# TensorE's transposes moved behind the scores of a turn, the last head's transposed chunks copied by ScalarE alone, and a softmax rescale factor in three Vector operations

## The chip, the cores and the metric

The kernel runs on all 8 cores of one Trainium2 chip. Each core works on one half of one of four sequences and no core waits for another. The metric is the device time of one execution, that of the slowest core, in microseconds (us). Each core has TensorE (PE in the profile, its weight loads PEld), VectorE (DVE), ScalarE (ACT), GpSimd (POOL, here only a DMA queue) and SyncE (SP, the other DMA queue). Every engine runs its own list of instructions in order, and semaphores join the lists.

## What is computed

A layer of attention with 16 heads of 128 columns over 4096 keys, then a layer norm, a routed low-rank expert layer and a second layer norm:

```python
scores = jnp.einsum('bqhd,bkhd->bhqk', xq, xk)
probs = jax.nn.softmax(scores.astype(jnp.float32), axis=-1).astype(xq.dtype)
out = jnp.einsum('bhqk,bkhd->bqhd', probs, xv).reshape(bsz, seqlen, dim)
x = _layernorm(x + out @ wo.T, axis=-1)
...
h = jnp.einsum('nd,erd->ner', x_flat, A)
y = jnp.einsum('ner,eor->neo', h, B) * SCALING
sel = jnp.take_along_axis(y, expert_idx[:, None, None], axis=1)[:, 0, :]
x = _layernorm(x + (sel * expert_weight[:, None]).reshape(...), axis=-1)
```

A core has x of shape (4096, 2048) for the keys and values, and its own 2048 rows as queries.

## The kernel before

The attention part is a loop of 1024 turns (`NSTEP`), 64 for each of the 16 heads. A turn `s` takes 128 query rows against 1024 of the 4096 keys; four turns, s % 4 = 0 to 3, make one block of 128 rows (`R = s // 4`). Below they are called turns 0 to 3 of a block. In a turn the engines do this:

- TensorE, `scores(s)` (L329): 2 matmuls of 128x512 into one half of `psS`, which has two halves. It waits until the exponential of turn s-2 is done.
- VectorE, `maximum(s)` (L616): the negated row maximum of the 1024 scores (L620). After turn 3 of a block L624 takes the minimum over the four.
- ScalarE, `exponent(s)` (L503): exp with the row sum into a probability buffer `PB` (L509), after `maximum(s)`. Behind the exponential of turn 3, `factors` (L513) makes four factors that bring the four chunks to one common maximum.
- VectorE, `gains(R)` (L627), behind `maximum` of turn 0 of the next block: product of factors and sums, their sum, the reciprocal, and the gain (L631, L633, L635, L637), each waiting for the one ahead. Then `rescale` (L639) multiplies two chunks behind `maximum` of turn 1 and two behind that of turn 2 (L644).
- TensorE, `turned(i)` (L342): 8 transposes of 128x128 of chunk i into `psQ`, one PSUM buffer. It waits for the rescale of chunk i and for the copy of chunk i-1 out of `psQ`.
- `place(i)` copies `psQ` into `PT`: VectorE when i % 4 == 0 (L646), else ScalarE (L495). Both engines come to it at the head of their turn i + 11, ahead of `maximum` and `exponent` of that turn; chunk i with i % 4 == 0 belongs to turn 3 of a block.
- TensorE, `values(G, ...)` (L354): in groups of 16 turns, 32 matmuls of transposed probabilities with the values, mostly 2 a turn, but none where s % 16 == 11 and three in each of the two turns after it. It starts 28 turns behind the scores.
- TensorE, `project` (L299), spread over the turns: the projections of the next head, 320 matmuls of 128x512 (L324) a head, thus 5 or 6 a turn, and eight jobs "T" of four transposes (L319). A job T uses the PSUM bank whose last user is the K or Q job before it, and waits for ScalarE's copy of that (`evacuate`, L483), to which ScalarE comes behind `place` in its turn. The last head (turns 960 to 1023) has no projection beside it but one job T.
- From turn 1013 on TensorE also has 6 matmuls a turn of the output projection (`out_project`, L370). The loop runs on without scores to turn 1050.

So a turn of TensorE is, in this order: scores(s), projections, output projection, values, turned(s-10). The main loop of TensorE:

```python
for s in range(NSTEP + VLAG):
    if s < NSTEP:
        scores(s)
        for p, k in turn_units(s):
            project(p, k)
    ...
    if 0 <= s - TLAG < NSTEP:
        turned(s - TLAG)
```

ScalarE's turn is place(s-11), the copy of a finished output group (turns s % 16 == 11), evacuate, exponent(s), factors; in the turns after 1023 also row sums and a root for the first layer norm tile (turns 1026 and 1027). VectorE's turn is place(s-11), maximum(s), gains or rescale. `TLAG` is 10 and `VLAG` 27.

GpSimd's queue loads x tiles (L229) and head weights ahead, and the output weights `woch` (L236) after the last projection. Behind the loop comes a tail of 16 tiles with the rest of the output projection, both layer norms and the experts, bounded by TensorE's matmuls.

Of the kernel before, what the change touches and what calls it, by code (L numbers as in the profile page):

```python
# [9 lines left out]
ALU = mybir.AluOpType  # L10
AX = mybir.AxisListType
# [15 lines left out]
def build_nc():  # L27
# [52 lines left out]
    lsum = e(nc.sbuf_tensor("lsum", [128, 12], F32))  # L80
    fch = e(nc.sbuf_tensor("fch", [128, 12], F32))
    gch = e(nc.sbuf_tensor("gch", [128, 12], F32))
    den = e(nc.sbuf_tensor("den", [128, 8], F32))
# [20 lines left out]
    def sem(name):  # L104
        return e(nc.semaphore("s_" + name))
# [6 lines left out]
    sN, sF, sG, sDV, sRS = sem("negmax"), sem("factor"), sem("gain"), sem("den"), sem("scaled")  # L112
    sTP, sTA, sTD = sem("turned"), sem("turnedA"), sem("turnedD")
# [13 lines left out]
    NSTEP = 64 * H  # L127
    NRB = 16 * H
    NG = 4 * H
    TLAG = 10  # L130
# [33 lines left out]
    def turn_units(s):  # L164
        hp = s // 64 + 1
        n = len(units[hp])
        if hp == H:
            return units[hp] if s % 64 == 6 else []
        return [units[hp][u] for u in range(n) if u * 64 // n == s % 64]

    def turn_jobs(s):
        return [p for p, k in turn_units(s) if k == (15 if jobs[p][0] != "T" else 0)]
# [26 lines left out]

    AV_FIRST = [0, 0, 3] + [6 + 2 * i for i in range(14)]  # L200

    def evac_count(i):
        return (3 * (i // 4) + i % 4, i // 4 + 1)

    def x_count(hp, t):
        return 16 * (4 * hp + t // 2 + 1)
# [1 line left out]
    with nc.Block() as block:  # L208
# [89 lines left out]
        def _(eng):  # L298
# [30 lines left out]
            def scores(s):  # L329
                h, r, c = s // 64, (s % 64) // 4, s % 4  # L330
                if s % 64 == 0:
                    eng.wait_ge(sPE, job_no[("K", h, 7)] + 1)
                if s >= 2:
                    eng.wait_ge(sE, s - 1)
                for j in range(2):
                    mm = eng.matmul(psS[:, (s % 2) * 1024 + j * 512:(s % 2) * 1024 + (j + 1) * 512],  # L336
                                    QB[h % 2][:, r * 128:(r + 1) * 128],
                                    KB[h % 2][:, c * 1024 + j * 512:c * 1024 + (j + 1) * 512],
                                    start=True, stop=True)
                mm.then_inc(sS, 1)  # L340

            def turned(i):  # L342
                R, c = i // 4, i % 4
                eng.wait_ge(sRS, i + 1)
                if i >= 1:
                    acts, dves = evac_count(i - 1)
                    eng.wait_ge(sTA, acts)
                    eng.wait_ge(sTD, dves)
                for w in range(8):
                    mm = eng.transpose(psQ[:, w * 128:(w + 1) * 128],  # L350
                                       PB[R % 4][:, c * 1024 + w * 128:c * 1024 + (w + 1) * 128], identb[:, :])
                mm.then_inc(sTP, 1)

            def values(G, first, last):  # L354
                if first == 0:
                    eng.wait_ge(sTA, 12 * (G + 1))
                    eng.wait_ge(sTD, 4 * (G + 1))
                    if G % 4 == 0:
                        eng.wait_ge(sPE, job_no[("T", G // 4, 7)] + 1)
                    if G >= 1:  # L360
                        eng.wait_ge(sO, G)
                for kt in range(first, last):
                    mm = eng.matmul(psO[:, :],  # L363
                                    VB[(G // 4) % 2][:, kt * 128:(kt + 1) * 128],
                                    PT[G % 2][:, kt * 512:(kt + 1) * 512],
                                    start=(kt == 0), stop=(kt == 31))
                if last == 32:
                    mm.then_inc(sAV, 1)
# [21 lines left out]
            for s in range(NSTEP + VLAG):  # L390
                if s < NSTEP:
                    scores(s)
                    for p, k in turn_units(s):
                        project(p, k)
                for q in range(ORATE * (s - OFIRST), min(ORATE * (s - OFIRST + 1), 16 * NIN)) if s >= OFIRST else ():
                    out_project(q // 16, q % 16)
                u = s - VLAG
                if u >= 0 and AV_FIRST[u % 16] < AV_FIRST[u % 16 + 1]:
                    values(u // 16, AV_FIRST[u % 16], AV_FIRST[u % 16 + 1])
                if 0 <= s - TLAG < NSTEP:  # L400
                    turned(s - TLAG)

            eng.wait_ge(sE, NSTEP)

# [21 lines left out]
            def hidden(i):  # L426
                eng.wait_ge(sTXS, flip_no[("x", i, 1)] + 1)
                if i == 0:
                    eng.wait_ge(sO, NG)
                    eng.wait_ge(sTA, 3 * NSTEP // 4)  # L430
                    eng.wait_ge(sTD, NSTEP // 4)
                    eng.wait_ge(sAT, 16)
                    eng.wait_ge(sLdG, 16)
                else:
                    eng.wait_ge(sMK, i)
                for mc in range(16):
                    eng.matmul(psA[:, 0:NE], XT[i % 2][:, mc * 128:(mc + 1) * 128],
                               wrtb[:, mc * 8:(mc + 1) * 8], start=(mc == 0), stop=(mc == 15))
                for mc in range(16):
                    mm = eng.matmul(psH[:, :], XT[i % 2][:, mc * 128:(mc + 1) * 128],  # L440
                                    AT[:, mc * 512:(mc + 1) * 512], start=(mc == 0), stop=(mc == 15))
                mm.then_inc(sH, 1)
# [39 lines left out]
        def _(eng):  # L482
# [12 lines left out]
            def place(i):  # L495
                G, j, c = i // 16, (i // 4) % 4, i % 4
                eng.wait_ge(sTP, i + 1)
                if G >= 2:
                    eng.wait_ge(sAV, G - 1)
                eng.copy(PT[G % 2].bitcast(F32).rearrange("p (k q) -> p k q", k=32)[:, 8 * c:8 * c + 8, j * 64:(j + 1) * 64],  # L500
                         psQ[:, :].bitcast(F32).rearrange("p (k q) -> p k q", k=8)).then_inc(sTA, 1)
# [69 lines left out]
                    evacuate(p)  # L571
            for s in range(NSTEP + VLAG + 1):
                i = s - 1 - TLAG
                if 0 <= i < NSTEP and i % 4 != 0:
                    place(i)
                if s >= VLAG + 16 and (s - VLAG) % 16 == 0:
                    output((s - VLAG) // 16 - 1)
                if 1 <= s <= NSTEP:
                    for p in turn_jobs(s - 1):
                        evacuate(p)  # L580
                if s < NSTEP:
                    exponent(s)
                    if s % 4 == 3:
                        factors(s // 4)
                for i in range(IN_TILES):
                    if s == out_turn(4 * i + 3) + 3:
                        row_sums(i, 0)
                    if s == out_turn(4 * i + 3) + 4:
                        root(i, 0)
# [25 lines left out]
        def _(eng):  # L615
# [11 lines left out]
            def gains(R):  # L627
                b = (R % 3) * 4
                eng.wait_ge(sF, R + 1)
                eng.wait_ge(sE, 4 * R + 4)  # L630
                eng.tensor_mul(den[:, 0:4], fch[:, b:b + 4], lsum[:, b:b + 4]).then_inc(sDV, 1)  # L631
                eng.wait_ge(sDV, 3 * R + 1)
                eng.reduce_sum(den[:, 4:5], den[:, 0:4], axis=AX.X).then_inc(sDV, 1)  # L633
                eng.wait_ge(sDV, 3 * R + 2)
                eng.reciprocal(den[:, 5:6], den[:, 4:5]).then_inc(sDV, 1)  # L635
                eng.wait_ge(sDV, 3 * R + 3)
                eng.tensor_scalar(gch[:, b:b + 4], fch[:, b:b + 4], den[:, 5:6], None, ALU.mult).then_inc(sG, 1)  # L637

            def rescale(R, c):  # L639
# [89 lines left out]

            for s in range(NSTEP + VLAG + 1):  # L730
                i = s - 1 - TLAG
                if 0 <= i < NSTEP and i % 4 == 0:
                    place(i)
                if s < NSTEP:
                    maximum(s)
                R, c = s // 4 - 1, s % 4
                if 0 <= R < NRB:
                    if c == 0:
                        gains(R)
                    elif c < 3:  # L740
                        rescale(R, 2 * c - 2)
                        rescale(R, 2 * c - 1)
                for n in range(NIN):
                    if s == out_turn(n) + 1:
                        add_residual(n)
                for t in range(IN_TILES):
                    if s == out_turn(4 * t + 3) + 4:
                        variance(t, 0)
                    if s == out_turn(4 * t + 3) + 5:
                        norm1(t)  # L750
# [88 lines left out]
```

## Time and profile before

| | us |
|---|---|
| time, median of 3 runs | 3066.5 (3065.61 to 3288.79) |
| the profiled execution | 3065.71 |
| its span on the slowest core (core 6) | 3064.2 |
| the other cores' spans | 3051.4 to 3064.0 |
| TensorE busy | 2867.6 (94%) |
| VectorE busy | 2194.0 (72%) |
| ScalarE busy | 2104.7 (69%) |

The profile shows one execution. The busy time of an engine is a share of the whole span and says nothing of one stage. Where an engine sat idle, the row says in brackets for how long before the instruction and what ended the wait. Matmuls are pipelined and their ends are modelled: 512 columns show as 0.38 us, but two matmuls in a row start 0.22 us apart, so that a distance between two starts is the safer measure. A row with x8 covers eight instructions, with the start of the first one.

### The profile page before, as it was taken

Reading aid. Unit: us, or ns where it says so; the run is one execution under the profiler, and the core shown is the slowest. Engines: PE = TensorE matmul, PEld = TensorE weight load, DVE = VectorE, ACT = ScalarE, POOL = GpSimd, SP = SyncE. Lnnn points to the kernel's source line nnn. Section 1 sums busy time; section 2 is a strip of 40 time slices with the busy share of each in tenths; the row PEclk is TensorE's granted clock in tenths of the full one; section 3 lists DMA queues with packets and bytes.
Section 4 is the critical chain, followed back from the end, with each engine's and each line's share of the span. In section 5 each row is a group of like instructions: output and inputs, shape, how many; then the busy total and the mean of one; then the engine's idle time right before and its main releaser. Section 6 shows DMA issues by size and latency. Waiting matters only on the chain.

```text
span 3064.2 us, 61154 instructions; the slowest of 8 cores (3051.4 to 3064.2 us)
## 1 busy us (share of the span) xinstructions
PE 2867.6 (94%) x19650; PEld 1549.4 (51%) x20032; DVE 2194.0 (72%) x4160; ACT 2104.7 (69%) x3858; POOL 91.7 (3%) x172
## 2 busy tenths in 40 slices
PE   5589999999999999999999999999999996899996
PEld 2245555555555555555555555555555553444442
DVE  0077878777878777877787877887787788725554
ACT  1167777777777777777777777777777777636665
POOL 0000000000000000000000000000000000000000
PEclk9899999999999999999999999999999999999997
DMA  9966665666657565656575747475746447172221
GB/s 142 153 125 114 125 123 113 123 121 118 132 114 135 111 129 107 132 109 133 114 135 107 143 94 147 96 142 101 138 98 131 87 87 128 39 169 70 76 70 69
DMA packets 44559, 352.15 MB, mean 115 GB/s; under 512 B 4448, under 2 KB 20832, under 8 KB 23008
## 3 DMA queue, kind: packets, MB, share of 16 engines
q0 software_dynamic: 24192, 314.62, 55.0%
q1 hardware_dynamic: 20064, 33.60, 3.1%
q8 instruction: 177, 2.90, 0.4%
q14 instruction: 126, 1.03, 0.1%
HBM read 637.64 MB, written 25.17 MB: 216 GB/s over the span
## 4 chain that ended last, share of the span: by engine, by line
PE 83%; DMA 5%; DVE 5%; issue 4%; ACT 3%; another core or an unknown queue 1%; DVEq 0%; ACTq 0%; POOL 0%; POOLq 0%
PE psP L324 31%; PE psQ L350 14%; PE psO L363 13%; PE psS L336 12%; PE psD L381 7%; DMA big<-xch 4%; DVE negm L620 3%; PE psE L454 2%; PE psH L440 2%; PE psP L319 1%; DMA big<-wh 1%; ACT big L509 1%; ACT big L500 1%; DVE big L644 1%
## 5 line engine op out<-in xcount | busy, mean ns | idle before, releaser
L620 DVE TENSOR_REDUCE negm<-psS 128x1 f32<-128x1024 f32 x1024 | 1251.2, 1222 | 513.4 <-PE psS L336 367.0
L324 PE MATMUL psP<-big 128*128 128x512 bf16 x5109 | 1287.0, 382 | 74.8 <-DMA big<-xch 71.7
L509 ACT ACTIVATE big<-psS,negm 128x1024 bf16<-128x1024 f32 x768 | 856.4, 1115 | 477.1 <-DVE negm L620 475.9
L324 PEld LDWEIGHTS psP<-big 128*128 128x128 bf16 x5120 | 500.0, 98 | 674.7 <-issue 97.9
L363 PE MATMUL psO<-big 128*128 128x512 bf16 x2042 | 598.0, 379 | 0.4
L336 PE MATMUL psS<-big 128*128 128x512 bf16 x1725 | 540.4, 380 | 16.9 <-ACT big L509 0.6
L350 PEld LDWEIGHTS psQ<-identb,big 128*128 128x128 bf16 x6144 | 396.4, 98 | 254.2 <-issue 113.0
L350 PE MATMUL psQ<-identb,big 128*128 128x128 bf16 x6144 | 468.4, 219 | 43.5 <-ACT big L500 35.4
L500 ACT COPY big<-psQ 128x512 f32<-128x512 f32 x768 | 442.5, 576 | 13.0 <-PE psQ L350 12.9
L509 ACT ACTIVATE pb<-psS,negm 128x1024 bf16<-128x1024 f32 x256 | 285.1, 1114 | 183.3 <-DVE negm L620 182.9
L644 DVE TENSOR_SCALAR big<-big,gch 128x1024 bf16<-128x1024 bf16 x768 | 335.3, 478 | 0.0
L363 PEld LDWEIGHTS psO<-big 128*128 128x128 bf16 x2048 | 198.0, 98 | 228.2 <-issue 2.9
L381 PE MATMUL psD<-big 128*128 128x512 bf16 x998 | 230.1, 379 | 1.4
L651 DVE COPY big<-psQ 128x512 f32<-128x512 f32 x256 | 176.9, 691 | 31.8 <-PE psQ L350 26.9
L350 PEld LDWEIGHTS psQ<-identb,pb 128*128 128x128 bf16 x2048 | 134.6, 98 | 74.4 <-issue 18.2
L350 PE MATMUL psQ<-identb,pb 128*128 128x128 bf16 x2048 | 156.1, 219 | 10.6 <-ACT big L500 9.7
L493 ACT CAST big<-psP 128x512 bf16<-128x512 f32 x192 | 112.6, 586 | 75.2 <-PE psP L324 75.2
L336 PEld LDWEIGHTS psS<-big 128*128 128x128 bf16 x2048 | 157.7, 98 | 4.8 <-issue 4.0
L381 PEld LDWEIGHTS psD<-big 128*128 128x128 bf16 x1024 | 98.9, 98 | 113.7
L509 ACT ACTIVATION_READ_ACCUMULATOR big<-psS,negm 128x1 f32 x768 | 149.6, 195 | 0.0
L229 POOL DMA_DIRECT2D big<-xch x120 | 66.0, 550 | 2292.7 <-PE psP L324 2246.2
L644 DVE TENSOR_SCALAR pb<-pb,gch 128x1024 bf16<-128x1024 bf16 x256 | 111.7, 479 | 0.0
(80 smaller groups left out, 1303.9 us busy)
## 6 DMA issues: line engine op xcount, KB each, us to landing
big<-xch POOLq DMA_DIRECT2D x128, 2048.0 KB, 13.6
big<-wh POOLq DMA_DIRECT2D x15, 1536.0 KB, 23.7
adram<-ost SPq DMA_DIRECT2D x64, 128.0 KB, 5.7
big<-woch POOLq DMA_DIRECT2D x4, 2048.0 KB, 39.8
big<-adram SPq DMA_DIRECT2D x4, 2048.0 KB, 13.0
y<-big SPq DMA_DIRECT2D x8, 1024.0 KB, 4.3
y<-pb SPq DMA_DIRECT2D x8, 1024.0 KB, 4.3
big<-xres POOLq DMA_DIRECT2D x13, 512.0 KB, 7.5
```

The source lines that it names most:

```text
L229: eng.dma_start(XB[t % 2][:, :], xch.ap()[t, :, :]).then_inc(sX[t % 2], 16)
L324: mm = eng.matmul(bank, WB[hp % 2][:, m * 2048 + k * 128:m * 2048 + (k + 1) * 128], XB[t % 2][:, k * 512:(k + 1) * 512], start=(k == 0), s ...
L336: mm = eng.matmul(psS[:, (s % 2) * 1024 + j * 512:(s % 2) * 1024 + (j + 1) * 512], QB[h % 2][:, r * 128:(r + 1) * 128], KB[h % 2][:, c * 1 ...
L350: mm = eng.transpose(psQ[:, w * 128:(w + 1) * 128], PB[R % 4][:, c * 1024 + w * 128:c * 1024 + (w + 1) * 128], identb[:, :])
L363: mm = eng.matmul(psO[:, :], VB[(G // 4) % 2][:, kt * 128:(kt + 1) * 128], PT[G % 2][:, kt * 512:(kt + 1) * 512], start=(kt == 0), stop=(k ...
L381: mm = eng.matmul(psD[:, (n % 2) * 512:(n % 2 + 1) * 512], AO[i // 4][:, dc * 512 + (i % 4) * 128:dc * 512 + (i % 4 + 1) * 128], WO[:, g * ...
L493: eng.copy(dst[:, t * 512:(t + 1) * 512], bank).then_inc(sPE, 1)
L500: eng.copy(PT[G % 2].bitcast(F32).rearrange("p (k q) -> p k q", k=32)[:, 8 * c:8 * c + 8, j * 64:(j + 1) * 64], psQ[:, :].bitcast(F32).rea ...
L509: eng.activation(PB[R % 4][:, c * 1024:(c + 1) * 1024], psS[:, (s % 2) * 1024:(s % 2 + 1) * 1024], AF.Exp, bias=negm[:, b + c:b + c + 1], ...
L620: eng.reduce_max(negm[:, b + c:b + c + 1], psS[:, (s % 2) * 1024:(s % 2 + 1) * 1024], axis=AX.X, negate=True).then_inc(sM, 1)
L644: eng.tensor_scalar(p, p, gch[:, b + c:b + c + 1], TINY, ALU.mult, ALU.max).then_inc(sRS, 1)
L651: eng.tensor_copy(PT[G % 2].bitcast(F32).rearrange("p (k q) -> p k q", k=32)[:, 8 * c:8 * c + 8, j * 64:(j + 1) * 64], psQ[:, :].bitcast(F ...
```

## The change

In TensorE's loop `turned` moves from the end of turn s-1 to behind the scores of turn s. Its chunk is the same (s-11), so the only two pieces that change places are scores(s) and turned(s-11). `on_dve` says which chunks VectorE copies: as before every fourth one, but none of the last 64, which ScalarE copies all. The counts of the semaphores follow it. `gains` does product and sum in one operation with an accumulator output, so that it is three operations with two waits between them, in place of four with three.

```diff
+    def on_dve(i):
+        return i % 4 == 0 and i < NSTEP - 64
+
     def evac_count(i):
-        return (3 * (i // 4) + i % 4, i // 4 + 1)
+        dves = sum(on_dve(k) for k in range(i + 1))
+        return (i + 1 - dves, dves)
...
             for s in range(NSTEP + VLAG):
                 if s < NSTEP:
                     scores(s)
+                if 0 <= s - 1 - TLAG < NSTEP:
+                    turned(s - 1 - TLAG)
+                if s < NSTEP:
                     for p, k in turn_units(s):
                         project(p, k)
...
                     values(u // 16, AV_FIRST[u % 16], AV_FIRST[u % 16 + 1])
-                if 0 <= s - TLAG < NSTEP:
-                    turned(s - TLAG)
...
-                if 0 <= i < NSTEP and i % 4 != 0:
+                if 0 <= i < NSTEP and not on_dve(i):
                     place(i)
...
-                eng.tensor_mul(den[:, 0:4], fch[:, b:b + 4], lsum[:, b:b + 4]).then_inc(sDV, 1)
-                eng.wait_ge(sDV, 3 * R + 1)
-                eng.reduce_sum(den[:, 4:5], den[:, 0:4], axis=AX.X).then_inc(sDV, 1)
-                eng.wait_ge(sDV, 3 * R + 2)
+                eng.scalar_tensor_tensor(den[:, 0:4], fch[:, b:b + 4], 1.0, lsum[:, b:b + 4], ALU.mult, ALU.mult,
+                                         accum_out=den[:, 4:5]).then_inc(sDV, 1)
+                eng.wait_ge(sDV, 2 * R + 1)
                 eng.reciprocal(den[:, 5:6], den[:, 4:5]).then_inc(sDV, 1)
-                eng.wait_ge(sDV, 3 * R + 3)
+                eng.wait_ge(sDV, 2 * R + 2)
                 eng.tensor_scalar(gch[:, b:b + 4], fch[:, b:b + 4], den[:, 5:6], None, ALU.mult).then_inc(sG, 1)
...
-                if 0 <= i < NSTEP and i % 4 == 0:
+                if 0 <= i < NSTEP and on_dve(i):
                     place(i)
```

## Rows read from the trace of the kernel before

**Rows 1.** Busy time in two stretches; columns PE, PEld, DVE, ACT, POOL, then clock, DMA
```profile
937.00:1094.00 157.00, 154.60 (x1094) 85.26 (x1112) 125.18 (x223) 117.36 (x224) 4.70 (x9) 1.00 0.63 122
...
2513.00:2635.00 122.00, 78.23 (x624) 41.26 (x634) 103.11 (x187) 86.98 (x166) 3.17 (x6) 0.99 0.51 99
```
**Rows 2.** TensorE's waits in the last head, 2513 to 2635 us: us, times, longest
```profile
PE psQ L350 <- ACT big L500: 38.8, 29, 1.9
```
**Rows 3.** Timeline of the last head: first turn (960) and first output projection (1013)
```profile
2512.99 0.59 PE L336 MATMUL psS<-big 128*128 128x512 bf16 x2
2513.43 0.59 PE L363 MATMUL psO<-big 128*128 128x512 bf16 x2
...
2635.40 0.59 PE L336 MATMUL psS<-big 128*128 128x512 bf16 x2
```
**Rows 4.** Timeline of the last head, scores of a turn 1 to those of the next
```profile
2561.64 0.59 PE L336 MATMUL psS<-big 128*128 128x512 bf16 x2
...
2562.34 1.22 DVE L620 TENSOR_REDUCE negm<-psS 128x1 f32<-128x1024 f32 x1 [0.67 <-PE psS L336]
...
2563.48 0.87 DVE L644 TENSOR_SCALAR big<-big,gch 128x1024 bf16<-128x1024 bf16 x2
2563.66 1.11 ACT L509 ACTIVATE big<-psS,negm 128x1024 bf16<-128x1024 f32 x1 [1.12 <-DVE negm L620]
...
2564.27 1.22 DVE L620 TENSOR_REDUCE negm<-psS 128x1 f32<-128x1024 f32 x1
...
2566.37 0.69 DVE L651 COPY big<-psQ 128x512 f32<-128x512 f32 x1
...
2568.29 1.11 ACT L509 ACTIVATE big<-psS,negm 128x1024 bf16<-128x1024 f32 x1 [1.50 <-DVE negm L620]
...
2569.85 0.16 DVE L631 TENSOR_TENSOR den<-fch,lsum 128x4 f32<-128x4 f32 x1 [0.22 <-ACT fch L516]
...
2570.40 0.61 PE L350 MATMUL psQ<-identb,pb 128*128 128x128 bf16 x8 [1.73 <-ACT big L500]
2570.65 0.23 DVE L637 TENSOR_SCALAR gch<-fch,den 128x4 f32<-128x4 f32 x1
...
2570.85 0.59 PE L336 MATMUL psS<-big 128*128 128x512 bf16 x2
```
**Rows 5.** The only three-operand Vector form near that size (groups by line)
```profile
L676 DVE SCALAR_TENSOR_TENSOR lnw<-lnw 128x1 f32<-128x1 f32 x32 | 7.0, 220 | 3.6
```
**Rows 6.** Timeline of a middle head, transposes of turn 3's chunk to turn 1's
```profile
963.42 0.61 PE L350 MATMUL psQ<-identb,big 128*128 128x128 bf16 x8
...
964.21 0.69 DVE L651 COPY big<-psQ 128x512 f32<-128x512 f32 x1
...
966.12 1.11 ACT L509 ACTIVATE big<-psS,negm 128x1024 bf16<-128x1024 f32 x1 [0.94 <-DVE negm L620]
...
967.13 0.19 ACT L509 ACTIVATION_READ_ACCUMULATOR big<-psS,negm 128x1 f32 x1
...
968.24 0.61 PE L350 MATMUL psQ<-identb,big 128*128 128x128 bf16 x8
```
**Rows 7.** Timeline of a job T in turn 3 of a block, and the copy ahead
```profile
953.93 0.59 PE L336 MATMUL psS<-big 128*128 128x512 bf16 x2
...
954.67 0.58 ACT L493 CAST big<-psP 128x512 bf16<-128x512 f32 x1
...
955.39 0.38 PE L319 MATMUL psP<-identb,big 128*128 128x128 bf16 x4
```
**Rows 8.** TensorE's waits in turns 13 to 26 of the first head, 170 to 206 us
```profile
PE psQ L350 <- ACT big L500: 3.3, 6, 1.1
```
**Rows 9.** Timeline behind the last scores, transposes that waited through ScalarE's row sums
```profile
2676.34 0.61 PE L350 MATMUL psQ<-identb,big 128*128 128x128 bf16 x8 [1.67 <-ACT big L500]
```
**Rows 10.** SyncE's first load for the output projection, and landing times of its line
```profile
2615.34 0.38 SPq L275 DMA_DIRECT2D big<-adram  x1
...
DMA to landing us min/median/max: 8.4/13.0/18.5
```

More of the change, by code:

```diff
@@ L355, in values @@
                 if first == 0:
-                    eng.wait_ge(sTA, 12 * (G + 1))
-                    eng.wait_ge(sTD, 4 * (G + 1))
+                    acts, dves = evac_count(16 * G + 15)
+                    eng.wait_ge(sTA, acts)
+                    eng.wait_ge(sTD, dves)
                     if G % 4 == 0:
@@ L429, in hidden @@
                     eng.wait_ge(sO, NG)
-                    eng.wait_ge(sTA, 3 * NSTEP // 4)
-                    eng.wait_ge(sTD, NSTEP // 4)
+                    eng.wait_ge(sTA, evac_count(NSTEP - 1)[0])
+                    eng.wait_ge(sTD, evac_count(NSTEP - 1)[1])
                     eng.wait_ge(sAT, 16)
```

## Prediction, written before the change was run

> **What bounds the kernel now.** I read the busy time in stretches first. In a middle head TensorE is busy 154.6 of 157 us; in the last head, up to turn 1013, it is busy 78.2 of 122 us while VectorE has 103.1 and ScalarE 87.0 [rows 1]. So fourteen of the heads are TensorE's own work, and the last is something else. The waits of that stretch name it: 38.8 us before the transposes, behind ScalarE's copy out of `psQ` [rows 2]. VectorE is not full either, so it is a loop through several engines. The timeline shows it, start to start [rows 4]: scores of turn 1 to its maximum 0.70, to its exponential 1.32, through ScalarE's copy and the transposes to VectorE's copy of turn 3's chunk 2.71, through the maximum to the exponential of turn 3 1.92, through factors and ScalarE's copy to the next transposes 2.11, and 0.45 from these to the scores of turn 1 behind them. The sum is 9.21 us a block, 2.30 a turn. The 53 turns from 960 to 1013 took 2635.40 - 2512.99 = 122.4 us [rows 3], or 2.31 each: the loop explains the stretch.
>
> TensorE's own work in an ordinary turn of a middle head: two matmuls take 2513.43 - 2512.99 = 0.44 us [rows 3], eight transposes 0.45 [rows 4]. With two scores, five projections and two values it is 9 x 0.217 + 0.45 = 2.40 us; the last head's 1.3 us a turn is far below its loop.
>
> **The last head: the order.** The last hop of the loop exists only because the transposes, which wait for ScalarE's copy, stand ahead of the scores on TensorE. Now the scores go first and wait only for the exponential two turns back; the loop is cut. What is late next has to be found among what is left:
>
> - *Through the scores.* Scores to maximum 0.70, to exponential 1.32 [rows 4], its length with the accumulator read 967.13 + 0.19 - 966.12 = 1.20 [rows 6], and 0.14 from the end of ScalarE's work to TensorE's start (954.67 + 0.58 to 955.39) [rows 7]. That is 3.36 for two turns, 6.7 a block.
> - *Through VectorE.* From the maximum of turn 3 to its exponential 1.32, from there to the start of `gains` 1.56, `gains` itself, then maximum to rescales 1.14, rescales to maximum 0.79, and both once more [rows 4]. `gains` is now 2570.65 + 0.23 - 2569.85 = 1.03. Without VectorE's copy and with `gains` at 0.83 (below) this is 1.32 + 1.56 + 0.83 + 2 x (1.14 + 0.79) = 7.57 us a block.
> - *Through ScalarE.* In the last head its queue is busy 87.0 us in 53 turns [rows 1]. The 13 copies that it takes over add 13 x 0.6 = 8 us (the copy's own spacing is no more than the 0.69 of VectorE's): 95 us, or 7.2 a block. The copies lie in the time in which it waits for the maximum (1.12 and 1.50 us in rows 4), so they cost nothing while VectorE's loop is the longer; without that cover they would cost the same 8 us.
>
> VectorE's loop is the longest. VectorE still copies two chunks of the head before, in turns 963 and 967; a copy puts 1.92 - 1.32 = 0.60 on its loop. The stretch becomes 53/4 x 7.57 + 2 x 0.60 = 101.5 us, where it was 122.4: **-20.9 us**.
>
> **Three operations for four.** From the first start to the fourth are 2570.65 - 2569.85 = 0.80 us, three steps of 0.27, of which 0.16 is the operation and 0.11 the hop to the next [rows 4]. Product and sum, two steps, become one. The trace has no such operation with an accumulator output. The nearest row is the three-operand form without it, 0.22 us [rows 5]: 0.22 + 0.11 = 0.33 in place of 0.53, so `gains` falls by 0.20 to 0.83. Bounds: a step like the others (0.76), or no gain at all (1.03), which is 13 x 0.20 = 2.6 us more. I take the middle one, as the form is the same. In the middle heads this is hidden behind TensorE. The Trainium skill ("VectorE: DVE Perf Modes", section "Two Vector instructions with no wait between them") says that an operation which also writes its accumulator is two instructions, the second an accumulator read; by that rule the saving would nearly vanish and the sum would be about 2.6 us higher. No row of VectorE bears it out yet; ScalarE's read of 0.19 us [rows 6] is of that kind.
>
> **The middle heads: what moves together.** The chain of rows 6 is transposes of turn 3's chunk, VectorE's copy (+0.79), exponential of turn 3 (+1.91), factors, ScalarE's copy, transposes (+2.12): 4.82 us, against two turns of TensorE, 4.80, or 4.58 in the two turns of each sixteen that have 0 and 3 values. It costs about 0.25 us in these, four times a head. Both ends of it move behind the scores, so it costs the same: 0.
>
> Shorter is another cover. The exponential of turn 3 now starts 0.43 + 0.79 + 1.91 = 3.13 us behind that turn's scores, and was 966.12 - (963.42 + 0.45) = 2.25 behind them. Scores of turn 1 need it: 3.13 + 1.20 + 0.14 = 4.47 us of 4.80, or of 4.58. So 0.33 us of cover is left (0.11 in the short pair) where 1.2 was. Behind ScalarE's later copy are queued an evacuation and the exponential of turn 0, for which the scores of turn 2 wait; these have another 2.4 us. I cost it at 0; without cover each 0.1 us costs 240 blocks x 0.1 = 24 us.
>
> **Jobs T.** In turn 3 of a block the T transposes follow ScalarE's evacuation by 0.14 us [rows 7]; TensorE's own work, scores from 953.93 and four projections, would have had them at 953.93 + 6 x 0.217 = 955.23, 0.16 earlier. The eight transposes now stand ahead of T, and ScalarE has no copy in this turn, so the wait ends: two such jobs in each of 15 heads, 15 x 2 x 0.16 = **-4.8 us**. The two jobs a head that fall in turn 2 keep their wait: there ScalarE's copy shifts with the transposes, and T with it.
>
> **The first head.** From turn 11 to 26 there are no values, a turn of TensorE is 7 x 0.217 + 0.45 = 1.97 us, and the loop of 9.21 shows: 3.3 us of waits [rows 8]. The new limit with VectorE's copy is the larger of 7.57 + 0.60 = 8.2 and of the 4.47 just found plus two turns of work, 8.4; four blocks give 4 x (9.21 - 8.4) = 3.2. I take **-3 us** (0 to 4).
>
> **Behind the last scores** the stream of TensorE is the same. ScalarE now copies chunk 1016 too, which lies behind the row sums of turn 1026: the transposes of 1017 wait where they did not. Those of 1018 waited 1.67 us for the root behind the row sums [rows 9], which comes no later than before; so the wait moves a turn ahead, 0. The load for the output projection is issued 20.1 us ahead of turn 1013 [rows 3, 10], soon 20.1 x 7.57 / 9.21 = 16.5; landing takes 8.4 to 18.5, so it costs nothing, or 2 us with the longest.
>
> **Sum.** -20.9 - 4.8 - 3 = -28.7 against the execution's own 3065.7: **3037 us**. The median of the runs is 3066.5, 0.8 above that execution, which is nothing here.
>
> **Rivals.**
> - *Half of it in the last head.* If another wait follows closely (ScalarE's copies in front of its exponentials, at 7.2 a block in sum, bunching behind the factors), only what leaves VectorE's path counts: 0.60 + 0.20 a block, 13 x 0.8 = 10.4 us. For it: three loops between 6.7 and 7.6. Against: each has 0.4 us or more to spare. 3065.7 - 10.4 - 7.8 = 3047 us; with the jobs T and first head not coming either, 3055.
> - *Nothing reaches the end.* The time saved in the last head comes back as a wait for the output projection's data or behind the row sums: 3062 to 3067. Against it are the covers above.
> - *Slower, by VectorE's copy behind the scores.* One mechanism, in every block of the first 15 heads: the exponential of turn 3 comes later than 3.13 us behind its scores and the scores of turn 1 wait. It decides from 0.33 + 28.7/240 = 0.45 us of extra delay; at 0.53, 0.20 x 240 = 48 us come on top of the -28.7: 3085 us. For it: the cover falls from 1.2 to 0.33. Against: every hop of the chain was read from rows in the same company, and two matmuls more in six-projection turns widen it.
>
> **Chances.** The forecast (3029 to 3044) 0.60; half in the last head (3044 to 3060) 0.25; nothing 0.06; slower 0.05; more than I count, below 3029, 0.04. The range of 8 in 10 is 3029 to 3058. About 2% (61 us) is what a measurement of this kernel can tell from no change; all but the far ends of these cases lie within it: faster 0.01, same 0.96, slower 0.03.
>
> **What the profile would show.** The stretch from turn 960 to 1013 near 101 us and hardly a wait before L350 in it; VectorE without L651 there and starting its maxima back to back; the middle heads at 157 us as before, with L651's start 1.2 us behind the scores of its turn; no T wait in turns 7 and 55 of a head; and the length of the new operation. I am wrong if scores (L336) begin to wait for the exponential (L509), or if the last head keeps a wait for L500 beyond a few us.

## The result, and the profile after

The changed kernel takes 3040.6 us (median of 4 runs, 3036.78 to 3041.62) against 3065.6 of the kernel before in the same comparison: ratio 0.992, 95% interval 0.990 to 0.993, 25 us faster. That is less than the 2% below which the prediction counts a time as the same, but the interval excludes no change. In some executions on this chip one die runs at a lower clock, whatever the kernel; the medians and ratios from here on leave these out, and a kernel told without an interval had only one or two executions without it.

The profiled execution took 3041.62 us, 24.1 less than that of before; the slowest core is now core 0 with a span of 3040.1. The mean of the eight spans fell from 3057.9 to 3030.7 us, 27.3. (TensorE's busy time is higher than before, 2888.1 us, though its work is the same: the page before has 19650 of its 20032 matmul records, this one all of them.) The busy time of the page, and in two stretches that answer to [rows 1] (columns as there), first the last head up to turn 1013, then a middle head:

```profile
PE 2888.1 (95%) x20032; PEld 1546.2 (51%) x20032; DVE 2146.7 (71%) x4144; ACT 2114.6 (70%) x3874; POOL 91.0 (3%) x172
```
```profile
2510.00:2609.00 99.00, 83.16 (x629) 37.22 (x628) 90.90 (x172) 89.93 (x173) 3.40 (x6) 1.00 0.64 122
941.00:1098.00 157.00, 155.25 (x1118) 85.57 (x1117) 122.84 (x223) 117.21 (x224) 4.94 (x9) 1.00 0.64 120
```

TensorE's waits in the last head, 2508.8 to 2609.7 us on core 0, where [rows 2] had 38.8 us before the transposes:

```profile
PE psS L340 <- ACT big L515: 10.3, 26, 1.3
PE psS L340 <- ACT pb L515: 2.9, 10, 0.6
PE psQ L354 <- issue: 2.4, 14, 0.2
```

They are gone; what is left, 13 us, stands before the scores, which wait for an exponential. The timeline of core 0, in order of time: a job T in turn 3 of a block of a middle head, a short pair of turns in the same head (one whose two turns have 0 and 3 values), the scores of turn 960, one block of the last head, the scores of turn 1013, and the transposes that meet the row sums.

```profile
950.60 0.59 PE L340 MATMUL psS<-big 128*128 128x512 bf16 x2
951.03 0.61 PE L354 MATMUL psQ<-identb,pb 128*128 128x128 bf16 x8
951.34 0.57 ACT L499 CAST big<-psP 128x512 bf16<-128x512 f32 x1
951.48 1.03 PE L328 MATMUL psP<-big 128*128 128x512 bf16 x4
952.19 0.69 DVE L656 COPY big<-psQ 128x512 f32<-128x512 f32 x1 [1.26 <-PE psQ L354]
952.35 0.39 PE L323 MATMUL psP<-identb,big 128*128 128x128 bf16 x4
...
961.05 0.61 PE L354 MATMUL psQ<-identb,big 128*128 128x128 bf16 x8
...
961.84 0.69 DVE L656 COPY big<-psQ 128x512 f32<-128x512 f32 x1 [0.89 <-PE psQ L354]
...
963.75 1.11 ACT L515 ACTIVATE big<-psS,negm 128x1024 bf16<-128x1024 f32 x1 [1.68 <-DVE negm L626]
...
965.04 0.57 ACT L506 COPY big<-psQ 128x512 f32<-128x512 f32 x1
965.18 0.59 PE L340 MATMUL psS<-big 128*128 128x512 bf16 x2
...
965.87 0.61 PE L354 MATMUL psQ<-identb,big 128*128 128x128 bf16 x8
...
2508.87 0.59 PE L340 MATMUL psS<-big 128*128 128x512 bf16 x2
...
2563.54 1.22 DVE L626 TENSOR_REDUCE negm<-psS 128x1 f32<-128x1024 f32 x1
...
2565.12 0.16 DVE L637 SCALAR_TENSOR_TENSOR den<-fch,lsum 128x4 f32<-128x4 f32 x1 [0.36 <-ACT fch L522]
2565.21 0.08 DVE L637 DVE_READ_ACCUMULATOR den<-fch,lsum 128x1 f32 x1
...
2565.40 0.16 DVE L640 RECIPROCAL den<-den 128x1 f32<-128x1 f32 x1
2565.67 0.23 DVE L642 TENSOR_SCALAR gch<-fch,den 128x4 f32<-128x4 f32 x1
...
2565.81 1.22 DVE L626 TENSOR_REDUCE negm<-psS 128x1 f32<-128x1024 f32 x1
...
2566.94 0.87 DVE L649 TENSOR_SCALAR big<-big,gch 128x1024 bf16<-128x1024 bf16 x2
...
2567.73 1.22 DVE L626 TENSOR_REDUCE negm<-psS 128x1 f32<-128x1024 f32 x1
...
2609.79 0.59 PE L340 MATMUL psS<-big 128*128 128x512 bf16 x2 [0.30 <-ACT big L515]
...
2649.46 0.61 PE L354 MATMUL psQ<-identb,big 128*128 128x128 bf16 x8 [1.83 <-ACT big L506]
...
2651.76 0.61 PE L354 MATMUL psQ<-identb,big 128*128 128x128 bf16 x8
```

Four readings. The last head's stretch from turn 960 to 1013 took 2609.79 - 2508.87 = 100.9 us, where [rows 3] had 122.4. In its block VectorE's maxima, gains and rescales follow each other without a wait but for the 0.36 us behind ScalarE's factors. In the short pair the scores of turn 1 start at 965.18, on time; the transposes behind them could start 0.44 later, at 965.62, and start at 965.87, 0.25 late. In the job T the transposes start at 951.48 + 4 x 0.217 = 952.35: no wait, where [rows 7] had 0.16.

By stages, read as distances between scores starts on the slowest core of either profile:

| stage | before | after |
|---|---|---|
| to turn 10 | 174.4 | 174.1 |
| turns 10 to 27 | 40.3 | 37.2 |
| turns 27 to 64 | 90.8 | 90.9 |
| turns 64 to 960 | 2207.4 | 2206.5 |
| turns 960 to 1013 | 122.4 | 101.1 (100.9 by the rows above) |
| turns 1013 to 1023 | 26.1 | 26.2 |
| turn 1023 to the end | 402.8 | 404.1 |

(The table, and every distance between starts of turns below, goes by the weight load in front of the scores, hence the 0.2.) A middle head without a wait for data took 157.43 us before and 157.15 now.

### The profile page after: what moved, and what is told of

The parts are those of the page before. It is cut to its first block, busy times and chain, and to the rows that moved or that the text cites. A ratio compares the mean times of both kernels' runs of the same rounds, so it can differ in the third digit from the quotient of the medians.

```text
span 3040.1 us, 61280 instructions; the slowest of 8 cores (3024.7 to 3040.1 us)
## 1 busy us (share of the span) xinstructions
PE 2888.1 (95%) x20032; PEld 1546.2 (51%) x20032; DVE 2146.7 (71%) x4144; ACT 2114.6 (70%) x3874; POOL 91.0 (3%) x172
## 4 chain that ended last, share of the span: by engine, by line
PE 86%; DMA 7%; issue 3%; DVE 2%; ACT 2%; ACTq 0%; DVEq 0%; POOL 0%; POOLq 0%
PE psP L328 33%; PE psQ L354 14%; PE psS L340 13%; PE psO L368 13%; PE psD L386 7%; DMA big<-xch 6%; PE psE L460 2%; PE psH L446 2%; PE psP L323 1%; DVE negm L626 1%; DMA big<-wh 1%; ACT big L499 0%; ACT big L515 0%; DVE big L649 0%; PE psT L419 0%
## 5 line engine op out<-in xcount | busy, mean ns | idle before, releaser
L328 PEld LDWEIGHTS psP<-big 128*128 128x128 bf16 x5120 | 461.5, 98 | 460.2 <-issue 102.1
L340 PE MATMUL psS<-big 128*128 128x512 bf16 x2048 | 609.4, 379 | 15.1 <-ACT big L515 11.5
L506 ACT COPY big<-psQ 128x512 f32<-128x512 f32 x784 | 456.4, 582 | 108.4 <-PE psQ L354 105.5
L340 PEld LDWEIGHTS psS<-big 128*128 128x128 bf16 x2048 | 196.1, 98 | 269.0 <-issue 54.3
L656 DVE COPY big<-psQ 128x512 f32<-128x512 f32 x240 | 165.9, 691 | 231.4 <-PE psQ L354 231.3
## 6 DMA issues: line engine op xcount, KB each, us to landing
big<-woch POOLq DMA_DIRECT2D x4, 2048.0 KB, 40.3
```

What stands on the lines that cost most here:

```text
L328: mm = eng.matmul(bank, WB[hp % 2][:, m * 2048 + k * 128:m * 2048 + (k + 1) * 128], XB[t % 2][:, k * 512:(k + 1) * 512], start=(k == 0), s ...
L656: eng.tensor_copy(PT[G % 2].bitcast(F32).rearrange("p (k q) -> p k q", k=32)[:, 8 * c:8 * c + 8, j * 64:(j + 1) * 64], psQ[:, :].bitcast(F ...
```

## Experiments

Each time is told with the length of the stretch from turn 960 to 1013 and of an undisturbed middle head; the kernel before has 122.4 and 157.43, the changed one 101.1 and 157.15.

**The order alone.** The changed kernel with the two other parts undone:

```diff
-        return i % 4 == 0 and i < NSTEP - 64
+        return i % 4 == 0
...
-                eng.scalar_tensor_tensor(den[:, 0:4], fch[:, b:b + 4], 1.0, lsum[:, b:b + 4], ALU.mult, ALU.mult,
-                                         accum_out=den[:, 4:5]).then_inc(sDV, 1)
+                eng.tensor_mul(den[:, 0:4], fch[:, b:b + 4], lsum[:, b:b + 4]).then_inc(sDV, 1)
+                eng.wait_ge(sDV, 3 * R + 1)
+                eng.reduce_sum(den[:, 4:5], den[:, 0:4], axis=AX.X).then_inc(sDV, 1)
```

> The move of the transposes behind the scores alone; VectorE still copies every fourth chunk in all heads, gains has four operations. Theory A (the loop of the last head ran through the transposes to the scores; cut, VectorE's own loop limits): with four operations and the copy that loop is 7.39 + 0.27 + 0.60 = 8.26 us a block, so turns 960 to 1013 take 109 us where they took 122.4 (before) and 101.1 (after); the middle heads lose 0.28 us each, the first head 3; time about 3046. Theory B (what pays is the work taken off VectorE, not the order): the stretch stays at 120 to 122 and the time at 3062 to 3066.

Measured: 3048.3 us, ratio 0.995 (0.994 to 0.997); stretch 112.1, head 157.15. The order alone gives 15 us of the 25, 10.3 of it in the last head, where theory B had almost nothing. The stretch is 3 us longer than worked out: a quiet block takes 8.44 us by the starts of its turns and not 8.26, for a reason that the fourth experiment shows.

**ScalarE's copies in the last head alone**, in the old order with four operations:

```diff
-                if 0 <= s - 1 - TLAG < NSTEP:
-                    turned(s - 1 - TLAG)
...
+                if 0 <= s - TLAG < NSTEP:
+                    turned(s - TLAG)
```

> ScalarE alone copies the last 64 chunks, old order of TensorE, four operations in gains. Theory A: the loop still runs through the transposes ahead of the scores; read start to start with ScalarE's copy in place of VectorE's it is 0.70 + 1.32 + 1.93 + 0.45 + 0.70 + 1.32 + 2.11 + 0.45 = 8.98 us a block instead of 9.21, so turns 960 to 1013 take 119 us, time about 3063. Theory B (VectorE's work pays): 0.60 us and more a block, the stretch 112 to 114, time 3056.

Measured: 3061.6 us in its best execution and 3071.2 in the profiled one, with stretches of 119.7 to 120.4 us on the eight cores. That is 2.0 to 2.7 us where theory A had 3 and B 8 or more; a quiet block takes 8.97 us where that of before takes 9.21. In the old order VectorE's copy is nearly worthless to take away, since the loop goes on through ScalarE's.

**Three operations in gains alone:** only that hunk of the change.

> Three operations for four in gains, nothing else. Theory A: gains lies on no loop of TensorE in the old order; the stretch from turn 960 stays at 122.4 us and the time at 3066. Theory B: 0.27 us in each of 13 blocks, 119 us, time 3062.5. Both: the operation itself takes 0.16 plus an accumulator read of 0.08 us, 0.27 to the reciprocal.

Measured: 3062.5 us, ratio 1.000 (0.999 to 1.001), stretch 122.4. Nothing, as theory A has it.

**The order and gains, VectorE's copies kept in the last head:**

```diff
-        return i % 4 == 0 and i < NSTEP - 64
+        return i % 4 == 0
```

> The changed kernel with the last head's copies given back to VectorE. Theory A: VectorE's loop 7.39 + 0.60 = 7.99 us a block, turns 960 to 1013 take 106 us (after: 101.1), so the time is about 3045, 5 above the changed kernel: the order is worth most. Theory B: with VectorE's copy back most of the gain is gone, 3058 to 3062.

Measured: 3044.6 us, ratio 0.994 (0.991 to 0.996), stretch 109.7, where theory A had 106. So order, gains and copies are worth 10.3, 2.4 and 8.6 us of the last head, taken one after the other; without the order, gains is worth 0 and the copies 2.0 to 2.7. Its timeline on core 6 shows why VectorE's copy costs more than the 0.60 that I gave it:

```profile
2560.95 1.22 DVE L626 TENSOR_REDUCE negm<-psS 128x1 f32<-128x1024 f32 x1
...
2564.00 0.87 DVE L649 TENSOR_SCALAR pb<-pb,gch 128x1024 bf16<-128x1024 bf16 x2
2564.18 1.11 ACT L515 ACTIVATE big<-psS,negm 128x1024 bf16<-128x1024 f32 x1 [0.24 <-DVE negm L626]
2564.19 0.61 PE L354 MATMUL psQ<-identb,big 128*128 128x128 bf16 x8
...
2564.97 0.69 DVE L656 COPY big<-psQ 128x512 f32<-128x512 f32 x1
...
2565.58 1.21 DVE L626 TENSOR_REDUCE negm<-psS 128x1 f32<-128x1024 f32 x1
...
2569.44 1.22 DVE L626 TENSOR_REDUCE negm<-psS 128x1 f32<-128x1024 f32 x1
```

The next operation of VectorE could start 0.79 us behind the start of the rescales, at 2564.79; the copy starts at 2564.97, 0.78 behind the transposes, which now stand behind the scores. 0.61 + 0.18 = 0.79 us a block, and 11 blocks of the last head whose copy the change takes from VectorE give 8.7 us; measured 8.6.

**How much cover the chain has.** The change moved VectorE's copy to behind the scores, and the prediction had a rival in that. One small copy into a tile of its own (0.20 us, start to start 0.30) was put in front of it, in the changed kernel (in the first 15 heads) and in the kernel before (in all):

```diff
+                eng.tensor_copy(pad[:, 0:128], identb[:, 0:128]).then_inc(sPad, 1)
+                eng.wait_ge(sPad, i // 4 + 1)
                 eng.tensor_copy(PT[G % 2]...
```

> The changed kernel with one small VectorE copy (128x128 bf16, about 0.15 us and a hop of 0.11) between the transposes' signal and VectorE's own copy, in the first 15 heads: the exponential of turn 3 comes about 0.26 us later. Theory A (the chain transposes, VectorE's copy, exponential, factors, ScalarE's copy, transposes is 4.82 us against two turns of 4.80, so it has no cover at all): some 12 blocks a head lose the 0.26 in full, 15 x 12 x 0.26 = 47 us, time about 3085. Theory B (what the prediction took as the limit, the scores of turn 1 with 0.33 us of cover): nothing in ordinary blocks, 0.15 in the four short pairs a head, 9 us at most, time 3040 to 3050.

> The kernel before with the same small VectorE copy in front of VectorE's own copy out of psQ, in all heads. Theory A (both ends of the chain from transposes to transposes moved together, so its cover is the same nothing in either order): the middle heads lose about what they lost in the new order, 3.5 us each, and the last head's loop of 9.21 gets 0.30 longer, 4 us; time 3066 + 53 + 4 = about 3120. Theory B (the old order had cover that the new one used up, as the prediction's rival has it): the middle heads stay at 157.5, time 3066 to 3072.

Measured: 3087.0 us, a head 160.8 (+3.6), and 3114.4 us, a head 160.6 (+3.2) with a stretch of 126.5 (+4.1). Theory A both times, in the main: the two orders lose about the same. But its count of 12 blocks that lose all and 4 that lose nothing is not what the turns show. By their starts, 8 of the 16 blocks of a head lose the full 0.30 us: the four short pairs and the four pairs of 4.80. The other 8 have a sixth projection in turn 0, their two turns take 5.00 us against the chain's 4.82, and of the 0.30 they lose 0.11 to 0.17 in the new order, 0 to 0.11 in the old. 8 x 0.30 + 8 x 0.12 = 3.4 us is what a head without other waits lost in the new order (157.16 to 160.54). So half of the blocks have no cover for VectorE's copy in either order, and the other half has 0.18 us. The rows of the changed kernel with the copy added (core 0, a pair of 4.80) show where:

```profile
947.95 0.61 PE L356 MATMUL psQ<-identb,big 128*128 128x128 bf16 x8
...
949.86 0.57 ACT L508 COPY big<-psQ 128x512 f32<-128x512 f32 x1
949.91 0.59 PE L342 MATMUL psS<-big 128*128 128x512 bf16 x2
...
950.68 0.61 PE L356 MATMUL psQ<-identb,big 128*128 128x128 bf16 x8 [0.17 <-issue]
```

The scores of turn 1 are on time at 949.91; the transposes behind them are late by 950.68 - 949.91 - 0.44 = 0.33 us, through ScalarE's copy: the 0.30 added and the 0.02 by which the chain was too long already.

**Evacuations first.** With the copy out of `psQ` now late in ScalarE's turn, the evacuation ahead of it might be free:

```diff
+                if 1 <= s <= NSTEP:
+                    for p in turn_jobs(s - 1):
+                        evacuate(p)
                 if 0 <= i < NSTEP and not on_dve(i):
                     place(i)
                 if s >= VLAG + 16 and (s - VLAG) % 16 == 0:
                     output((s - VLAG) // 16 - 1)
-                if 1 <= s <= NSTEP:
-                    for p in turn_jobs(s - 1):
-                        evacuate(p)
```

> The changed kernel with ScalarE's evacuations of the projections ahead of its copy out of psQ in each turn. Theory A: in the new order the evacuation is ready at the head of the turn while the copy has to wait for the transposes behind the scores, so the two jobs T a head that fall in turn 2 lose their wait of 0.65 us: 15 x 2 x 0.65 = 20 us, time about 3021. Theory B: the copy, now 0.57 us later, holds up the next exponential or the next transposes by as much, no gain: 3038 to 3045.

Measured: 3048.0 us, ratio to before 0.996 (0.993 to 0.998), a head 157.7 to 158.2: 7 us slower than the changed kernel, and worse than either theory. The waits of the jobs T in turn 2 did go, 0.66 us each, but others came, in turn 1 of six blocks a head with an evacuation in turn 0:

```profile
953.34 0.57 ACT L494 COPY big<-psP 128x512 bf16<-128x512 bf16 x1
953.56 0.59 PE L340 MATMUL psS<-big 128*128 128x512 bf16 x2
...
953.80 0.59 ACT L506 COPY big<-psQ 128x512 f32<-128x512 f32 x1
...
954.72 0.61 PE L354 MATMUL psQ<-identb,pb 128*128 128x128 bf16 x8 [0.57 <-ACT big L506]
```

There ScalarE is late behind the exponential of turn 3 (VectorE's copy put it there), and the evacuation pushes its copy by 0.46 us. These blocks have a cover of 0.18, so that about 0.3 is left: five such turns 1 of a head take 2.70 us where they took 2.40. The one in the rows lost more, 954.72 - 953.56 - 0.44 = 0.72; this turn was already 0.2 to 0.3 late in four of the middle heads of the changed kernel, this one among them, for a reason that the rows do not give.

**ScalarE copies all chunks of all heads:**

```diff
-        return i % 4 == 0 and i < NSTEP - 64
+        return False
```

> The changed kernel with all chunks of all heads copied by ScalarE, none by VectorE. Theory A: VectorE's maximum of turn 3 no longer stands behind the transposes, so the chain of 4.82 us shrinks by about 1.1 and the waits of 0.25 us in four short pairs a head end: 15 x 4 x 0.25 = 15 us, time about 3026; ScalarE has 118 + 16 x 0.58 = 127 of 157 us a head and stays hidden. The first head's turns 10 to 27 fall from 37.2 towards 35. Theory B: ScalarE's queue becomes late where copy, evacuation and group output meet (turn 3 of a block), and TensorE waits as long as before or longer: 3040 to 3060.

Measured: 3032.6 us, ratio 0.990 (0.987 to 0.993), between the two theories and by its interval not told apart from the changed kernel. Turns 10 to 27 took 34.4 us, as theory A has it, and the last head's stretch 99.1, together 4.8 less than in the changed kernel, but a middle head takes 157.34, which is 0.2 more. The short pairs' waits went (1 us a head), and each job T in turn 3 got the wait of those in turn 2, 0.66 us, since ScalarE's copy now stands ahead of its evacuation there too:

```profile
935.78 0.59 ACT L506 COPY big<-psQ 128x512 f32<-128x512 f32 x1 [0.35 <-PE psQ L354]
936.27 0.59 ACT L499 CAST big<-psP 128x512 bf16<-128x512 f32 x1
...
937.00 0.38 PE L323 MATMUL psP<-identb,big 128*128 128x128 bf16 x4 [0.50 <-ACT big L499]
```

**Both.**

> Both: evacuations first and ScalarE alone copies, in all heads. Theory A: the two waits are separate, so the gains add: 20 + 15 us, time about 3005, and the middle heads take about 154.7 us where they took 157.2. Theory B: they share ScalarE's spare time and the sum is no better than the better one of them: 3021 or more.

> The version with evacuations first and ScalarE alone copying, in the new order, once more for an interval: one undisturbed run gave 2995.4. Both theories: 2994 to 2998, ratio to the kernel before 0.977 to 0.979.

Measured: 2995.4 us, and in the second comparison 2996.7, ratio 0.978 (0.977 to 0.980); a head takes 154.7 us, no more than TensorE's own work in it: 576 matmuls of 0.217, 64 times 0.45 for the transposes and eight jobs T of 0.22 give 155.6. Alone the two edits gave +7 and -8 us against the changed kernel, together -44; in an undisturbed middle head +0.6, +0.2 and -2.5. Each removes the wait that spoils the other. This version beats both kernels. Between 300 and 2480 us TensorE waited for a copy out of `psQ` three times on its slowest core, 1.0 us in all, and never for an evacuation; over the whole span its first two waits are these:

```profile
PE psP L328 <- DMA big<-xch: 69.2, 10, 23.9
PE psS L340 <- ACT big L515: 9.7, 30, 0.9
```

**Both, in the old order of TensorE:** the same kernel with the transposes back at the end of the turn.

> The same two edits (evacuations ahead of the copies on ScalarE, ScalarE alone copies, three operations in gains) but with TensorE's old order, transposes at the end of a turn. Theory A (the order is what pays in the last head and what gives the evacuation its place in the others): turns 960 to 1013 fall back to 119 to 120 us from 99.1, and in the middle heads the copy behind an evacuation is late for the transposes at the turn's end, so a head takes 157 us or more instead of 154.7; time 3045 to 3065. Theory B (the two edits on ScalarE are worth their 35 us in either order): the middle heads take 155, only the last head is slower, time about 3018.

Measured: 3063.3 us, ratio 0.999 (0.998 to 1.001), stretch 119.4, a head 157.4 to 158.1. The order that is worth 15 us alone is worth 67 with the two edits. In the old order the last head's loop stands, and the copy behind an evacuation is late for the transposes at the end of its turn (core 0):

```profile
1000.65 0.57 ACT L493 COPY big<-psP 128x512 bf16<-128x512 bf16 x1
...
1001.11 0.60 ACT L505 COPY big<-psQ 128x512 f32<-128x512 f32 x1
...
1001.96 0.61 PE L354 MATMUL psQ<-identb,big 128*128 128x128 bf16 x8 [0.21 <-ACT big L505]
```

## Why the prediction was right, and where it was not

- **The last head.** -20.9 was worked out, -21.3 measured. The loop of 9.21 us through the transposes was the limit (order alone and copies alone show it from both sides: by the starts of turns a quiet block took 9.21 us before, 8.97 with the copies alone, where 8.98 was worked out, and 8.44 with the order alone), and VectorE's loop took its place: from maximum of turn 0 to those of turns 1 and 2 the rows above have the distances that were used. A quiet block takes 7.40 us by the turns' starts where 7.57 was said. Two terms are behind this. `gains` was mis-sized: 0.83 was taken, the new operation and its read end within one step of 0.28 (2565.12 to 2565.40), so that `gains` takes 0.78, measured as the 1.03 was, and the next maximum starts ahead of its end, 0.69 behind its start (2565.81). So 53/4 x 7.40 = 98.1. On the other side VectorE's two remaining copies cost 0.79 and 0.93 us and not 0.60: behind the scores the transposes, and with them the copy, come later than VectorE is free. The head's first block took 7.9 us by the turns' starts, three turns behind an output copy on ScalarE took 0.15 more, and turn 1002 took 0.35 more; these were left out. The errors cancel, so that the closeness of the two numbers is in part luck.
- **The rule on the accumulator.** The Trainium skill ("VectorE: DVE Perf Modes", "Two Vector instructions with no wait between them") says that such an operation is two instructions; the trace agrees, with a DVE_READ_ACCUMULATOR of 0.08 us beside each of the 256. But what I hung on it, that the saving would nearly vanish, did not come: the read starts while the first instruction still shows as busy, and the pair costs one step.
- **The middle heads.** "Both ends move together" is right: 0.25 us in the short pair as before, and 0.28 us a head gained at the jobs T of turn 3 (0.32 said). Over 15 heads that is 4.2 of the 4.8 us. On core 0 it does not show in the stage table, since its waits for x tiles between 300 and 2500 us were 5.1 us where the slowest core before had 1.9; on core 6 turns 64 to 960 went from 2207.4 to 2201.9. That is the larger part of what is missing between the -28.7 of the sum and the -24.1 of the slowest cores.
- **The first head.** -3 said, 40.3 to 37.2 measured, but by luck. From turn 16 on a block took 8.66 to 8.77 us, where 8.4 was said, after 9.15 to 9.17: 0.4 to 0.5 saved and not 0.8. The rest came in turns 10 to 15, which took 1.8 us less. What fits is not the limit by the scores of turn 1 but the chain from transposes to transposes, 4.82 + 2 x 1.97 = 8.76, the same step that fails below; with the delay of 0.30 us in that chain these turns took 38.4, four times 0.30 more.
- **Behind the last scores.** The wait moved a turn ahead as said: 1.83 us at 2649.46, nothing worth the name at 2651.76 [rows 9]. From turn 1013 on the kernel takes 1.5 us more, not 0. Half a microsecond of it is one more set of transposes, which used to stand ahead of turn 1013's scores and now stands behind them; the rest I have not taken apart.
- **The cover, where the prediction failed.** It gave the exponential of turn 3 a cover of 0.33 us before the scores of turn 1, and the slower rival its point at 0.45 us of extra delay. The scores do not decide: the transposes behind them wait for ScalarE's copy behind that same exponential, and the prediction had the numbers itself, 4.82 us against 4.80. So the cover is nothing in half of the blocks and 0.18 us in those with a sixth projection, and 0.30 us of delay already cost 46 us (3087.0 against 3040.6). The old order has no more, though the prediction gave it 1.2: the same delay cost it 50 us (3114.4 against 3064.4 in its comparison), 4 of them in the last head. The rival was no nearer than thought, as the hops did not grow, but its price and its point were wrong.
- **A sign of being wrong that came.** The prediction named scores that wait for an exponential. In the last head they do, 13.2 us in 36 waits, and it is no failure of the mechanism: TensorE has less work there than VectorE's loop takes, and since the transposes no longer wait, the scores do, for an exponential that follows VectorE's maximum. In the middle heads, where the sign would have meant the slower rival, core 0 shows no such wait between 300 and 2500 us, and core 6 two, 1.1 us in all.
- **The other rivals.** "Half in the last head" fell, since ScalarE's loop, though its queue is busy 89.9 of 99 us, did not become the longer. "Nothing reaches the end" fell: the load for the output projection kept its cover, and TensorE shows no wait for a DMA from 2610 us on.

## What to carry to other kernels

Read a stage that no engine fills as a loop, start to start, and ask which hop exists only because of the order in one engine's list; here it was eight transposes ahead of two matmuls. Check every consumer of a late result, not just the next on the path: the cover is the smallest one, and a delay of a fraction of a microsecond put on purpose in front of the suspected hop measures it. Count the cover block by block: where one turn has one matmul more, it is another. Then try the edits in pairs: two that alone gave 7 us more and 8 us less gave 44 together, and next to nothing without the new order.

## What was not expected of the hardware

VectorE's read of its accumulator (0.08 us, from 2565.21) ends with the operation that fills it (2565.12 + 0.16 = 2565.28), while half of ScalarE's 0.19 us lies behind the end of its exponential [rows 6]. And the three-operand form took 0.16 us on 128x4 elements with a constant as its scalar, less than the 0.22 us of the same form on 128x1 with a column of memory as its scalar [rows 5]; which of the differences between the two makes it was not tried.

Some hand-overs come about 0.35 us late, always at the same place of a program on both cores looked at (0 and 6), and at other places in the kernel before. In the changed kernel VectorE's copy at 952.19 starts 1.16 us behind its transposes, where the copy at 961.84 starts 0.79 behind them, and at 2587.67, in turn 1001, `gains` starts 0.52 us behind the factors in place of 0.17, which makes turn 1002 long. No row gives a reason.
